# A Mamba-and-attention block on one core: prologue reordered, four unit-vector products moved to GpSimd, heads stage reordered

## The edit

The prologue takes another order: the first product that needs only the first weight block no longer waits for two; the convolution of sequence 0 moves from between the maxima to the weight splits; its step sizes and tanh move to the middle of the head turns, with a PSUM bank of their own; the turn of the first maxima goes ahead of the turn of sequence 1; norms of the first half start a step earlier. The unit vectors of the second half of sequence 0 (four products over 128x512) are made by GpSimd, not DVE. Half of the first experts' weights is split by ScalarE at the prologue's end and by DVE in four parts in the first heads stage, and that stage also takes ten states' scans, not six. In every heads stage TensorE does the last projection and the two v products of a step ahead of weighing and between turns, ScalarE's last two steps are ordered anew with the late decays last, GpSimd selects ahead of the root, and two small steps come earlier.

```diff
...
+    def step_bank(s):
+        return U[1][:, 0:SEQ] if s == 0 else J[1][:, 0:SEQ]
...
             if g == 0:
-                if not isinstance(s, int) or s < LAST:
+                if s == 0:
+                    pe.wait_ge(t_lo, NL - 1)
+                elif s < LAST:
                     pe.wait_ge(g_vec, (s + 1) * KG + 12)
...
             pe.wait_ge(c_vec, s * KC + 3)
-            pe.wait_ge(t_lo, (s + 1) * NL)
-            mm(J[1][:, 0:SEQ], dtwT[:, :], xf[:, :], start=True, stop=True).then_inc(dt_ready, 1)
+            if s == 0:
+                pe.wait_ge(v_done, 2)
+            else:
+                pe.wait_ge(t_lo, (s + 1) * NL)
+            mm(step_bank(s), dtwT[:, :], xf[:, :], start=True, stop=True).then_inc(dt_ready, 1)
...
             turn(0)
-            pe.wait_ge(w_low, 2)
             for j in range(NJ):
+                if j < 2:
+                    pe.wait_ge(w_low, j + 1)
                 project(0, j)
...
                     scores_for_max(0, n)
+                if n == 1:
+                    step_sizes(0)
                 if n == 3:
...
                     project_v(0, 3)
+            turn_max(0, 0)
             turn(1)
-            step_sizes(0)
-            turn_max(0, 0)
             pe.wait_ge(d_w2, 16)
...
                     gate_logits(i - 1)
+                if old and k == 0:
+                    turn_y(i - 1)
                 if k == 0:
                     turn_max(i, 1)
-                if new and k < NP - 1:
+                if new and k < NP:
                     project(i + 1, k)
+                if new and k >= NP:
+                    project_v(i + 1, 2 * (k - NP))
                 if 1 <= k <= NP:
                     weigh(i, k - 1, older)
-                if new and k >= NP:
-                    project_v(i + 1, 2 * (k - NP))
-                    project_v(i + 1, 2 * (k - NP) + 1)
-                if old and k == 0:
-                    turn_y(i - 1)
                 if k >= 2:
                     turn_o(i, k - 2)
-                if new and k == NP - 1:
-                    project(i + 1, k)
+                if new and k >= NP:
+                    project_v(i + 1, 2 * (k - NP) + 1)
                 if old and k == 9:
...
                     fn(spt[:, 2, :], spt[:, 1, :], ACT.Ln, bias=1.0).then_inc(setup_act, 1)
-                if j == 5:
+                if j == 4:
                     norm_qk(0, 0)
...
                 high(0, n)
+                if n == 3:
+                    act.wait_ge(setup_vec, 4)
+                    with_gelu_and_tanh()
+                    step_tanh(0)
+                    with_exp_and_ln()
                 if n in (1, 5):
...
                     copy_v(0, n // 4 * 2 + 1)
-            act.wait_ge(setup_vec, 4)
-            with_gelu_and_tanh()
-            step_tanh(0)
-            with_exp_and_ln()
             copy_max(0, 0)
+            split_w1(0)
         def body(i, older, old, new, newer):
-            for k in range(NP + 2):
-                if k >= 3 and k != NP:
+            for k in range(NP - 2):
+                if k >= 3:
                     copy_ot(i, k - 3)
-                if k < NP:
-                    exps(i, k)
+                exps(i, k)
                 if k == 0:
                     copy_max(i, 1)
-                if new and 1 <= k <= NP:
+                if new and k >= 1:
                     copy_raw(i + 1, k - 1)
-                if k == NP - 1:
-                    copy_ot(i, NP - 3)
-                if k < NP:
-                    decay(i, 2 * k)
-                    decay(i, 2 * k + 1)
+                decay(i, 2 * k)
+                decay(i, 2 * k + 1)
                 if new and k == 5:
                     norm_qk(i + 1, 0)
-                if new and k >= 8:
-                    copy_v(i + 1, 2 * k - 16)
-                    copy_v(i + 1, 2 * k - 15)
-                if old and k == 7:
-                    gate_exps(i - 1)
+            copy_ot(i, NP - 5)
+            exps(i, NP - 2)
+            if new:
+                copy_raw(i + 1, NP - 3)
+            exps(i, NP - 1)
+            copy_ot(i, NP - 4)
+            if new:
+                copy_raw(i + 1, NP - 2)
+            decay(i, 12)
+            decay(i, 13)
+            copy_ot(i, NP - 3)
+            if new:
+                copy_raw(i + 1, NP - 1)
+                copy_v(i + 1, 0)
+            copy_ot(i, NP - 2)
+            if new:
+                copy_v(i + 1, 1)
+            if old:
+                gate_exps(i - 1)
+            if new:
+                copy_v(i + 1, 2)
+            decay(i, 14)
+            decay(i, 15)
+            if new:
+                copy_v(i + 1, 3)
             copy_ot(i, NP - 1)
...
             root_g(1)
+            for n in range(4):
+                units(0, 1, n)
...
             for k in range(NP + 1):
+                if k < NP:
+                    select(i, k)
                 if old and k == 0:
                     root_o(i - 1)
-                if k < NP:
-                    select(i, k)
                 if older and k == 0:
...
             for n in range(3):
-                if n == 2:
+                if n == 1:
                     dve.wait_ge(d_cols, 16 * 7)
...
                                        wh[:, n * HD:(n + 1) * HD], ALU.mult, ALU.subtract).then_inc(w_low, 1)
+            for n in range(3):
+                convolve(0, n)
             dve.wait_ge(d_small, 16 * 10)
...
                                            ).then_inc(setup_vec, 1)
+                    for n in range(1, 4):
+                        norm_step(0, 0, n)
                 if j == 5:
...
                 if j == 6:
-                    for n in range(1, 4):
-                        norm_step(0, 0, n)
+                    units(0, 0, 0)
+                    units(0, 0, 1)
             norm_step(0, 1, 0)
-            for n in range(4):
-                units(0, 0, n)
+            units(0, 0, 2)
+            units(0, 0, 3)
             for n in range(1, 4):
...
                 low(0, n)
-                if n == 1:
-                    for n2 in range(4):
-                        units(0, 1, n2)
                 if n % 2 == 1:
...
                     g_step(1, 6)
-                if 3 <= n <= 5:
-                    convolve(0, n - 3)
             for n in range(7, 10):
-        def split_w1(half):
+        def split_w1(half, part, parts):
             dve.wait_ge(w1_high, half + 1)
-            V.scalar_tensor_tensor(w1l[:, half * W1COLS:(half + 1) * W1COLS], W132, WS,
-                                   w1h[:, half * W1COLS:(half + 1) * W1COLS], ALU.mult, ALU.subtract
-                                   ).then_inc(w1_low, 1)
+            n = W1COLS // parts
+            c0 = half * W1COLS + part * n
+            V.scalar_tensor_tensor(w1l[:, c0:c0 + n], W132[:, part * n:(part + 1) * n], WS,
+                                   w1h[:, c0:c0 + n], ALU.mult, ALU.subtract).then_inc(w1_low, 1)
...
         G_AT = {0: (0, 1), 3: (2,)}
-        O_AT = {1: (5,), 3: (6, 7), 4: (8,), 5: (9, 10), 8: (12, 13)}
+        O_AT = {1: (5,), 3: (6, 7), 4: (8,), 5: (9, 10), 9: (12, 13)}
         O_LAST_AT = {2: (0, 1, 2), 3: (5,), 4: (6, 7, 8), 5: (9, 10), 7: (12, 13), 8: (14,), 9: (15,)}
-        SCAN_AT = {1: 0, 3: 1, 5: 2, 6: 3, 8: 4, 9: 5}
+        SCAN_AT = {1: (0,), 3: (1,), 5: (2,), 6: (3,), 8: (4,), 9: (5,)}
+        FIRST_SCAN_AT = {1: (0, 1), 2: (2,), 3: (3,), 4: (4,), 5: (5,), 6: (6,), 7: (7,), 8: (8,), 9: (9,)}
...
                     norm_step(i + 1, 0, 0)
+                states = (SCAN_AT if old else FIRST_SCAN_AT).get(k, ())
                 if k == 6:
-                    scan(i, SCAN_AT[k])
-                    add_state(i, SCAN_AT[k])
+                    for d in states:
+                        scan(i, d)
+                        add_state(i, d)
                 if new and k == 6:
...
                     norm_step(i + 1, 1, 0)
+                if old and k == 0:
+                    add_y(i - 1)
                 if older:
...
                         e_step(i - 2, n)
-                if old and k == 0:
-                    add_y(i - 1)
                 if old:
...
                         g_step(i + 2, n)
-                if k in SCAN_AT and k != 6:
-                    scan(i, SCAN_AT[k])
-                    add_state(i, SCAN_AT[k])
+                if k != 6:
+                    for d in states:
+                        scan(i, d)
+                        add_state(i, d)
+                if not old and 2 <= k < 2 + W1PARTS:
+                    split_w1(0, k - 2, W1PARTS)
             for m in range(NE + 2):
...
                     add_expert(i - 1, m - 2)
-                if m == 0:
+                if old and m == 0:
                     for d in (6, 7):
...
                         norm_step(i + 1, 1, n)
-                if 2 <= m <= NE:
+                if old and 2 <= m <= NE:
                     scan(i, m + 7)
                     add_state(i, m + 7)
+                if not old and 1 <= m <= 6:
```

(24 more changed lines are left out.)

## What the kernel has to compute

```python
xn = layernorm(x)                                   # x: 16 sequences x 256 x 128
# branch 1: state-space scan, 16 states for each of 128 channels
xf = depthwise_conv3(xn) + conv_b
dt = sigmoid(xf @ dt_w.T + dt_b) * (DT_MAX - DT_MIN) + DT_MIN
s  = exp(dt * A) * s + dt * xf * b                  # along the sequence; A = -softplus(a_log)
y  = sum_d(s * c)
# branch 2: attention with 16 heads of 64, then 8 experts, all weighted by a gate
h = layernorm(xn) * ln_g + ln_b
q, k, v = h @ Wq, h @ Wk, h @ Wv
q, k = q / |q| * q_scale, k / |k| * k_scale
out = softmax(causal(q @ k.T * 10)) @ v @ Wo
h2 = layernorm(out) * ln_g + ln_b
gate = softmax(h2 @ gate_w + gate_b)
moe = sum_e(gate_e * (gelu(h2 @ w1_e + b1_e) @ w2_e + b2_e))
result = x + y + layernorm(moe) * ln_g + ln_b
```

## Baseline

| what | value |
|---|---|
| time, median of 3 runs | 1153.08 us (1151.35 to 1153.33) |
| profiled execution, its time and its span | 1151.3 us, 1149.6 us |
| TensorE (PE) matmul busy | 1085.4 us, 94% |
| VectorE (DVE) busy | 949.1 us, 83% |
| ScalarE (ACT) busy | 788.6 us, 69% |
| GpSimd (POOL) busy | 259.5 us, 23% |
| one scan of a state, L1164, and its addition, L1174 (mean) | 693 ns, 502 ns |
| chain that ended last | PE 82%, DVE 7%, ACT 5%, issue 3%, POOL 2% |

### One profiled run, no edit

One profiled execution on the slowest core, in us unless ns is written; L12 is line 12 of the kernel. 1 busy time (PEld: TensorE's weight loads), 2 busy tenths in 40 slices (PEclk: granted clock), 3 DMA queues, 4 the chain that ended last, 5 costly groups with the idle time before them and its releaser, 6 DMA issues.

```text
span 1149.6 us, 27557 instructions
## 1 busy us (share of the span) xinstructions
PE 1085.4 (94%) x10435; PEld 915.3 (80%) x10435; DVE 949.1 (83%) x2544; ACT 788.6 (69%) x1772; POOL 259.5 (23%) x324
## 2 busy tenths in 40 slices
PE   4884999999999999999999999999999999999897
PEld 1573788888878888887888888888888888888797
DVE  7789789798888989788897979889798888978663
ACT  5582967769486775948667595866759587685553
POOL 2050312314041231404123030311303132130100
PEclk9895999999999999999999999999999999999999
DMA  6001000000000000000000000000000000000000
GB/s 206 6 1 46 2 11 6 1 11 6 11 6 2 15 2 11 6 11 6 1 16 2 11 6 11 6 1 16 2 11 6 11 7 6 6 6 1 7 2 10
DMA packets 18722, 14.60 MB, mean 13 GB/s; under 512 B 2408, under 2 KB 16160, under 8 KB 18592
## 3 DMA queue, kind: packets, MB, share of 16 engines
q1 hardware_dynamic: 17680, 12.76, 3.7%
q10 hardware_dynamic: 912, 0.09, 0.1%
HBM read 10.75 MB, written 2.10 MB: 11 GB/s over the span
## 4 chain that ended last, share of the span: by engine, by line
PE 82%; DVE 7%; ACT 5%; issue 3%; POOL 2%; POOLq 0%; DVEq 0%; ACTq 0%
PE O L555 19%; PE O L458 13%; PE S L474 5%; PE U L537 5%; PE U L539 5%; PE U L538 5%; PE J L374 4%; PE S L439 3%; PE S L396 3%; PE J L337 3%; PE U L439 3%; PE S L392 3%; PE O L465 2%; PE J L339 2%; PE J L338 2%
## 5 line engine op out<-in xcount | busy, mean ns | idle before, releaser
L763 ACT ACTIVATE hid<-U,b1c 128x256 f32<-128x256 f32 x512 | 200.9, 475 | 176.4 <-PE U L539 176.2
L555 PE MATMUL O<-w2s,hid 128*128 128x128 f32 x2048 | 251.0, 276 | 0.0
L555 PEld LDWEIGHTS O<-w2s,hid 128*128 128x128 f32 x2048 | 238.6, 192 | 2.9
L458 PEld LDWEIGHTS O<-Vx,P 128*128 128x128 f32 x1536 | 187.3, 192 | 45.1 <-POOL P L897 18.4
L458 PE MATMUL O<-Vx,P 128*128 128x66 f32 x1536 | 190.5, 274 | 16.4 <-ACT OT L742 10.2
L1164 DVE TENSOR_TENSOR_SCAN st<-aexp,u 128x256 f32<-128x256 f32 x256 | 177.5, 693 | 3.0 <-ACT aexp L748 3.0
L889 POOL TENSOR_TENSOR raw<-raw,nr 128x512 f32<-128x512 f32 x120 | 122.5, 1048 | 134.0 <-DVE nr L1032 134.0
L897 POOL TENSOR_SCALAR_AFFINE_SELECT P<-P 128x512 f32<-128x512 f32 x128 | 83.9, 656 | 210.1 <-ACT P L736 210.1
L537 PE MATMUL U<-h2h,w1h 128*128 128x256 f16 x480 | 130.8, 273 | 0.0
L539 PE MATMUL U<-h2h,w1l 128*128 128x256 f16 x480 | 130.8, 273 | 0.0
L538 PE MATMUL U<-h2l,w1h 128*128 128x256 f16 x480 | 130.8, 273 | 0.0
(11 more groups left out here) (201 smaller groups left out, 2132.8 us busy)
## 6 DMA issues: line engine op xcount, KB each, us to landing
xin<-in_L_attn_x SPq DMA_DIRECT2D x16, 128.0 KB, 2.1
xres<-in_L_attn_x SPq DMA_DIRECT2D x16, 128.0 KB, 2.3
hid<-in_L_ffn_w SPq DMA_DIRECT2D x2, 1024.0 KB, 6.3
out_dram<-fin SPq DMA_DIRECT2D x16, 128.0 KB, 1.8
raw<-in_L_ffn_Wq SPq DMA_DIRECT2D x1, 512.0 KB, 4.6
raw<-in_L_ffn_Wk SPq DMA_DIRECT2D x1, 512.0 KB, 6.5
raw<-in_L_ffn_Wv SPq DMA_DIRECT2D x1, 512.0 KB, 7.4
wos<-in_L_ffn_Wo SPq DMA_DIRECT2D x1, 512.0 KB, 11.1
```

What stands on the lines that cost most here:

```text
L458: last = mm(dst, P32[:, p % 3, a, c0:c0 + P], Vx[:, kb, 2 * p + a, :], start=(kb == 0), stop=(kb == t))
L555: last = mm(O[e % 2][:, t * P:(t + 1) * P], hid[:, e % 2, m, t * P:(t + 1) * P], w2s[:, e * FC + m, :], start=(m == 0), stop=(m == FC - 1))
L763: fn(hid[:, e % 2, f % FC, :], U[q % 2][:, m * SEQ:(m + 1) * SEQ], ACT.Gelu_apprx_tanh, bias=b1c[:, f:f + 1], scale=1.0 / WS).then_inc(gel ...
```

## Timing with the edit

Faster: a run takes 2.6% less time than it did.

The change made the kernel faster: 1122.11 us (median of 4 runs, 1120.17 to 1125.40) against 1153.20 us, a ratio of 0.9735 with a 95% interval of 0.9709 to 0.9762. The forecast was 1128 us with a range of 1117 to 1142 us.

What follows compares the result with a forecast made beforehand. TensorE was taken to bound all bodies but the first, VectorE the prologue's end and first experts' stage. Prologue 4, first body 5 and later heads stages 16 made 25 us less, so 1128 us; range 1117 to 1142 us.

Steps and rivals of the forecast that it cites:

- The later heads stages: Each heads stage after the first: shorter waits ahead of weighings, 0.9 to 1.2 us from each of about 15 sequences, 16 us.
- the select ahead of the root: Start of each later heads stage: the first weighing waits 0.34 us for GpSimd's select, which moves earlier.
- a projection fills the late gap: Late in each later heads stage: a projection moves into the 0.57 us wait of a weighing for ScalarE's copy.
- The way to a slower kernel: Late decays delay output product and turns 1.2 us in 15 sequences, first heads stage eats 9 us: 1162 us; slower 0.04.
- The prologue: Start of the kernel: moved unit products, convolution steps and an earlier first product, less ScalarE's added work, net 4 us.
- unit products put at 2.40 us: Prologue: four unit products leave VectorE, where they took 2.40 us in the chain.
- a first product put earlier by a weight split: Prologue: the first product starts about a weight split earlier.
- three convolution steps: Prologue: steps of 0.32, 0.39 and 0.39 us in the chain move to where TensorE and ScalarE are the limit.
- ScalarE's table loads in the middle of the turns: Prologue: two table loads amid the turns, and a weight split ahead of the first exponentials, count against the gain.
- The first body: One weight split (2.20 us) and four states' scans and additions leave the experts' stage, 6.6 us; counted as 5 us.
- The first heads stage, which was to give back part of the gain: First body: its heads stage has room for VectorE's moved work, but some delays of the weighing come back.
- all that was gained ahead of the second body: Prologue and first body: gains there move the end by the same amount, as TensorE is the later limit.

## Review

### Why the forecast of a gain held, and why it was too small

**Main cause.** Two thirds of the gain come from the order of steps in the 15 heads stages after the first, not from the prologue. One such stage went from 30.90 to 29.49 us, and the experts' stage from 36.71 to 36.71. Put into the old kernel alone, the new order at the start of the stage (select, turn of y and its addition earlier) took 8.9 us off, and the new order of its late steps on TensorE and ScalarE 12.2 us: 21.1 of the 31.1 us. The heads stages of bodies 1 to 14 fell by 18.4 us in all, and by 7.6 and 11.1 us with the two parts alone. TensorE is the limit there, so every wait that was closed came off the end.

**The later heads stages were put at 16 us; they gave 22.** The step named the right waits, ahead of the first weighing and of a late one, but took 0.9 to 1.2 us for each stage: the brackets of 0.34 and 0.57 us and a little for the gap ahead of the last v product. The stage gave 0.58 us at its start and 0.81 at the late steps. A bracket counts from the modelled end of the matmul before it, and a projection listed at 0.38 us is followed by the next 0.22 us after its start. From start to start, the first weighing stood 0.72 us behind the projection before it and stands 0.21 behind it now; the late one stood 0.95 us behind a turn, where now a projection follows after 0.22; the last v product stood 0.44 us behind the one before it, now 0.26. That is 0.51 + 0.73 + 0.18 = 1.42 us, what the stage lost. The rest of the miss is the last stage, which gave 3.65 us and not about 1. About 1.6 us of that is clock: in the kernel with TensorE's late steps alone in the new order, whose last body has the program of before, it took 27.29 us at the full granted clock, against 28.88 with a stretch at 0.63. The other 2.06 us (27.29 - 25.23) are the new orders: two of its waits shrank from 1.63 to 0.87 and from 1.78 to 0.51 us.

**Why the start gave 0.58 us was told wrongly.** The forecast put it on the select ahead of the root, which is what the wait's bracket said. The select alone changed nothing (1153.8 against 1152.8 us): the weighing also needs the bank from which y is added; in the kernel before that addition ended at 387.16 us and the select at 387.32, and the weighing began at 387.38. With both moved, the wait went.

**That a projection fills the late gap was half of the reason.** With TensorE's new order alone the gap is filled, but a v product then waits 0.49 us for ScalarE, and the kernel gains 3.9 us, not 12.2. With ScalarE's new order alone it loses 3.5 us. TensorE needs work for the gap, and ScalarE has to make the copies in the order in which TensorE then asks for them.

**The way to a slower kernel** was that ScalarE's late decays would hold up the output product and VectorE's fuller first heads stage would eat the 9 us of prologue and first body. Its time, 1162 us, does not follow from these terms: 15 times 1.2 us on 1153, with the 9 us gone, is 1171. With TensorE's matching order the decays do not hold the product up. With ScalarE's order alone the stage did become longer, by 0.26 us; its trace shows the last v product waiting, and the output product follows late by that.

**The prologue was put at 4 us; its scores start 6.0 us earlier.** The step that failed is a term put at nothing: the turn of the first maxima, which now goes ahead of the turn of sequence 1. In the kernel before it waited 1.30 us for VectorE's copies of sequence 1, and the first scores came behind it:

```profile
44.88 1.01 DVE L1067 TENSOR_REDUCE mxn<-O 128x2 f32<-128x256 f32 x2
...
46.82 0.66 PE L410 MATMUL J<-ident,mxn 128*128 128x128 f32 x2 [1.30 <-DVE hT L1002]
...
48.05 0.40 PE L439 MATMUL S<-mT,sel 64*128 64x256 bf16 x2 [0.56 <-ACT mT L716]
```

In the kernel after:

```profile
40.74 1.01 DVE L1101 TENSOR_REDUCE mxn<-O 128x2 f32<-128x256 f32 x2
...
42.01 0.29 PE L449 MATMUL S<-mT,sel 64*128 64x256 bf16 x2 [0.50 <-DVE mxn L1101]
```

From the start of the last two maxima to the first scores passed 3.17 us before and 1.27 after, 1.90 us less. It was 1.27 us too with prologue and first body alone changed, and 3.04 to 3.16 in the five kernels with one part of the heads stage changed, which keep the old prologue. What had been priced came out near the forecast. The first maxima came 3.84 us earlier (28.25 us against 32.09), for unit products put at 2.40 us and a first product put earlier by a weight split, which took 1.22 us. From there to the last two maxima only 0.30 us was saved, though three convolution steps of 1.10 us in all had left. ScalarE's table loads in the middle of the turns and its split of the experts' weights cost little at their place: VectorE waited 0.18 us for the copy behind the table loads, and the exponentials behind the split waited 0.35 us for TensorE and not for ScalarE.

Moving the unit products to GpSimd cost nothing: they took 4.04 us there against 2.40 on VectorE, and were done 2.9 us ahead of the first turn that reads them. The Trainium skill's page GPSIMD Engine Reference, section 4.1 Engine selection, puts GpSimd at about twice VectorE's time for two inputs; here it is 1.7 times (4.04 to 2.40 us), and that is what counts here. In the run with prologue and first body alone the scores start only 4.3 us earlier, at a granted clock of 0.81 from 24 to 30 us and 0.96 from there to the scores, where the whole change had 1.00; so 4 to 6 us is as close as these runs tell.

**The first body was put at 5 us; it gave 3.2.** VectorE's busy time in the first experts' stage fell by 5.0 us, where the forecast had 6.6 leave it: of the four scans one had run in the heads stage already, which held 7 scans before and 10 after. And 1.6 us of what that freed became a new wait. ScalarE's split of the second half of the experts' weights, 1.90 us, now stands ahead of the copies of a turn, and VectorE waits 2.08 us for them. The first heads stage, which was to give back part of the gain, took only 0.15 us more. Nor did all that was gained ahead of the second body reach the end, as the forecast had assumed: the heads stage of the second body went from 32.18 to 31.77 us, 1.0 us less of a gain than the usual one. Its first 5.3 us ran at a granted clock of 0.55, where the first 5.7 us of that stage had 0.75 before; that this is the whole reason was not shown.

### What to carry to other kernels

A wait's bracket names the releaser that came last; before one counts on removing it, one looks for the one that came next to last, because here the addition of y ended only 0.2 us before the select and kept the whole wait. When an engine that is almost full feeds the limiting one, the two programs have to be reordered together: in the stage that repeats, each half alone gave -0.16 and +0.26 us, both gave -0.81 (-3.9, +3.5 and -12.2 us of the kernel's time). A stage that runs 15 times is worth more than the prologue, even where the prologue's idle time looks larger.

### What the runs showed of the hardware that had not been expected

**The clock dips behind a short wait in some runs and not in others.** The last heads stage has no projections to fill its waits, and it ran at different granted clocks in different kernels, also where its program was the same. The stretch behind its first weighing, in the kernel before:

```profile
1063.20:1067.80 4.60, 4.58 (x45) 3.85 (x45) 3.00 (x9) 1.94 (x5) 1.54 (x3) 0.63 0.01 4
```

in the kernel with the late steps on TensorE alone, which has that stage unchanged:

```profile
1061.22:1066.22 5.00, 4.78 (x60) 4.39 (x60) 3.45 (x12) 2.74 (x7) 2.18 (x4) 1.00 0.01 3
```

and in the kernel with the late steps on ScalarE alone:

```profile
1067.86:1072.86 5.00, 4.78 (x42) 4.14 (x44) 3.20 (x10) 1.90 (x5) 1.54 (x3) 0.56 0.01 3
1072.86:1080.36 7.50, 7.36 (x42) 6.40 (x40) 3.69 (x9) 2.73 (x7) 1.31 (x2) 0.50 0.06 19
```

All three opened the stage with a wait of TensorE of 1.63 us for GpSimd, and one of them kept its clock, so the wait alone does not decide. Of the six kernels whose wait there was 1.63 to 1.78 us, four dipped right behind it and two did not; in the kernel after and in the one with the new start of the heads stage alone the wait is 0.87 us, and the clock stayed at 1.00 behind it. At 1.00 the score products started 0.11 us apart, in the dip 0.21, so a mean of 0.63 is a mix of two levels, 2.4 and 1.2 GHz. The Trainium skill's page TensorE: Matmul & The Clock Gate, section Part 1: The HAM clock gate, names these two as the states of the clock; the trace agrees. The last heads stage alone took 27.29, 28.88 and 32.10 us in these three kernels. This may be part of why the parts measured alone (8.9 us for the start of the heads stage, 12.2 for its late steps, 5.5 for prologue and first body) add up to 26.6 and not to 31.1 us; that the remaining 4.5 us are all clock was not shown.

**VectorE slows beside GpSimd.** An addition of a state reads two operands from SBUF. In the kernel after, one that overlaps GpSimd's products takes more than twice as long as one that overlaps nothing of GpSimd:

```profile
392.79 2.44 POOL L920 TENSOR_TENSOR raw<-raw,nr 128x512 f32<-128x512 f32 x2
394.43 1.08 DVE L1208 SCALAR_TENSOR_TENSOR y<-st,bc,y 128x256 f32<-128x256 f32 x1
400.40 0.48 DVE L1208 SCALAR_TENSOR_TENSOR y<-st,bc,y 128x256 f32<-128x256 f32 x1
```

All 17 that overlap a product took 1.08 us, and all 191 that overlap nothing of GpSimd 0.48 to 0.49; in the kernel before one overlapped a product. The mean of all 240 rose from 502 to 556 ns (555 with the late steps alone in the new order), 13 us of VectorE's time in all, off the path that sets the end. The Trainium skill's page GPSIMD Engine Reference, section 1 Specifications, says that GpSimd shares its SBUF interfaces with VectorE and that instructions with two SBUF inputs feel it; the trace agrees.
